# Graph network, last pass: where the sums of the oldest group stand in TensorE's step

**Profile.** The page is one execution under the profiler, slowest core; times in us unless marked ns, Lnnn a source line. Parts: engine busy times, 40 slices in busy tenths (PEclk is TensorE's granted clock), DMA queues, the critical chain, the costliest instruction groups (busy, mean ns, idle before and its releaser), DMA issues.

```text
span 6008.2 us, 96893 instructions
## 1 busy us (share of the span) xinstructions
PE 3871.8 (64%) x21445; PEld 3362.4 (56%) x21446; DVE 3446.9 (57%) x8266; ACT 2802.7 (47%) x7344; POOL 3492.7 (58%) x3527
## 2 busy tenths in 40 slices
PE   4544444443166565566677777777767888887886
PEld 4444444443155455455555555555657777777776
DVE  3444444446343333334756666666657777777778
ACT  3555555556331111111455555555535555555555
POOL 4666666664546666664266666666246666666662
PEclk7677777776577777777878888887879888898988
DMA  6555555553222222222111111111046556655552
GB/s 176 172 169 169 169 169 168 168 170 111 76 79 66 66 68 67 67 67 53 32 50 46 46 47 45 46 46 45 21 131 178 175 174 175 176 176 173 175 177 86
DMA packets 532878, 671.20 MB, mean 112 GB/s; under 512 B 114521, under 2 KB 364991, under 8 KB 532642
## 3 DMA queue, kind: packets, MB, share of 16 engines
q0 software_dynamic: 138064, 341.31, 20.7%
q1 hardware_dynamic: 392290, 327.49, 18.0%
q10 hardware_dynamic: 2416, 1.18, 0.1%
HBM read 524.32 MB, written 85.91 MB: 102 GB/s over the span
## 4 chain that ended last, share of the span: by engine, by line
PE 26%; another core or an unknown queue 26%; issue 19%; DVE 18%; DVEq 6%; ACT 4%; DMA 1%; SPq 0%; ACTq 0%; POOL 0%; POOLq 0%
DVE acc L1068 11%; PE banks L1045 10%; DVEq L1073 3%; PE banks L1700 2%; PE banks L1470 2%; PE banks L1634 2%; PE banks L1155 2%; DVEq L1068 2%; PE banks L1631 1%; PE banks L1697 1%; PE banks L1439 1%; PE banks L1452 1%; PE banks L514 1%; ACT e_apart L1135 1%
## 5 line engine op out<-in xcount | busy, mean ns | idle before, releaser
L1068 DVE TENSOR_TENSOR acc<-acc,banks 128x256 f32 (+1 forms) x3520 | 1351.6, 384 | 2034.7 <-remote 1314.6
L979 POOL DMA_INDIRECT e_rows<-fsv_t,e_index x820 | 916.3, 1117 | 468.5 <-issue 212.1
L979 POOL DMA_INDIRECT e_rows<-kv_t,e_index x820 | 774.8, 945 | 503.4 <-issue 308.0
L979 POOL DMA_INDIRECT e_rows<-x_t,e_index x792 | 747.1, 943 | 498.2 <-issue 222.4
L979 POOL DMA_INDIRECT acc<-up_t,e_index x800 | 759.0, 949 | 464.6 <-issue 239.2
L1155 PE MATMUL banks<-acc,e_sel_t 128*128 x1760 | 389.7, 393 | 719.6 <-ACT e_sel_t L1141 652.6
L1045 PE MATMUL banks<-e_rows,acc 128*128 x1760 | 551.3, 468 | 425.2 <-DVE acc L1000 339.5
L1155 PEld LDWEIGHTS banks<-acc,e_sel_t 128*128 128x128 f32 x1760 | 345.7, 293 | 749.6 <-issue 748.9
L1045 PEld LDWEIGHTS banks<-e_rows,acc 128*128 128x128 f32 x1760 | 400.2, 239 | 506.1 <-issue 442.5
L1301 ACT ACTIVATE e_rows<-banks,e_rows 128x128 f32<-128x128 f32 x832 | 229.6, 378 | 954.6 <-remote 645.4
L1018 ACT ACTIVATE e_away<-node_iota,local 128x128 f32<-128x128 f32 x1760 | 555.7, 387 | 3.2 <-issue 2.9
(11 more groups left out here) (233 smaller groups left out, 7591.1 us busy)
## 6 DMA issues: line engine op xcount, KB each, us to landing
e_near<-near_d SPq DMA_DIRECT2D x220, 258.0 KB
sel_d<-e_sel_t SPq DMA_DIRECT2D x220, 256.0 KB
e_sel_t<-sel_d SPq DMA_DIRECT2D x220, 256.0 KB
e_far<-acc SPq DMA_DIRECT2D x880, 64.0 KB
e_resets<-reset_d SPq DMA_DIRECT2D x220, 128.0 KB
acc<-in_attr_rows SPq DMA_DIRECT2D x207, 128.0 KB
e_rows<-kv_t,e_index POOLq DMA_INDIRECT x820
e_rows<-fsv_t,e_index POOLq DMA_INDIRECT x820
```

The costliest lines, as they stand in the source:

```text
L979: G.indirect_dma_start(out=self.rows[:, u, i, 0:self.width], out_offset=None, in_=self.table, in_offset=bass.IndirectOffsetOnAxis(ap=index ...
L1068: V.tensor_tensor(to, to, bank[n_bank][:, col:col + self.sums].unsqueeze(1), ALU.add).then_inc(self.s_added[i], 1)
```

**Timings so far.**

| | before |
|---|---|
| time, median of 3 (lowest to highest) | 5999.59 us (5998.94 to 6003.56) |
| profiled execution, its own time | 6009.99 us |
| its span | 6008.2 us |
| PE / VectorE / ScalarE / GpSimd busy in the span | 64% / 57% / 47% / 58% |
| the last pass in the span | about 4,450 to 5,960 us |

**Computes.**

```python
f_src = feat @ W_src.T + b_src            # likewise f_dst, f_v; 128 channels
a = f_src[src] + f_dst[dst]
e = jnp.where(a >= 0, a, 0.2 * a)
ex = jnp.exp(e - seg_max(e, dst)[dst])
sa = ex / segment_sum(ex, dst)[dst]
rst = segment_sum(f_v[src] * sa, dst)
```

**Modification.** In the list of the last pass's stages, `sums` moves ahead of the other two of TensorE's stages. Nothing else is changed.

```diff
             ps.run([(0, gather), (0, load_far), (1, load_resets),
-                    (4, below_top), (1, both_ends), (5, sums),
+                    (5, sums), (4, below_top), (1, both_ends),
                     (5, distance), (2, take), (4, shrinks), (5, at_zero), (4, exps),
                     (3, leaky), (6, scaled), (5, message), (6, ps.add(0, s_scaled)), (3, forward), (6, ps.add(1)),
                     (3, backward), (6, ps.add(2)), (6, ps.add(3))])
```

**After the run.** Change in run time: +5.1%.

| | before | after |
|---|---|---|
| time, median of 8 (lowest to highest) | 6002.66 us (5998.94 to 6009.98) | 6306.24 us (6295.69 to 6322.39) |
| ratio (95% interval) | | 1.0507 (1.0494 to 1.0520) |
| span of the profiled execution | 6008.2 us | 6307.1 us |

What follows compares the result with a forecast made beforehand. TensorE bounded the last pass before; after, a one-step loop through TensorE and ScalarE, 7.1 us at full clock, 7.8 at the mixed clock, taken as 7.5. 1.0 us times 220 groups, about 220 us, gave 6220 us, range 6100 to 6340.

Steps and rivals of the forecast that it cites:

- The loop: Last pass after the change: sums, differences and ScalarE's stretch in series within one step, 7.1 us at full clock.
- The step of before: Last pass before the change: 920 matmuls in 150 us read as 23 steps of 6.52 us.
- TensorE's "issue" time: Most of a step's time in which TensorE is not busy; some would hide in the new waits, so 7.5 us.
- the term for the clock: TensorE's matmuls in the last pass: at the present mix of clocks 3.12 us become 3.8, the whole 7.8.
- VectorE's product fits beside it: Last pass: VectorE's product runs beside the series through TensorE and ScalarE; no time was added for it.
- The way to the other side: TensorE lags until ScalarE's work is done, and earlier-freed rows end GpSimd's 50 us wait: 5950 us; chance of faster 0.04.
- The rival: Follow-up forecast: sums at the head of the step, by the seam, cost by themselves, 6050 us or more; no chance given.

**Why the prediction held in direction and came out short in size.**

**The main cause.** The kernel took 1.0507 times as long because the sums of a group came to stand right behind that group's differences and the both-ends matmuls. They need the group's selection matrix, the last thing that ScalarE makes in a step, and ScalarE begins that step with the exponentials, which wait for the differences. So TensorE and ScalarE, which had worked side by side, took turns. The number that shows it: with the selection matrix alone made a step earlier and the change left in, the ratio fell from 1.0507 to 1.0169, and the same edit without the change gave 0.9994. A further copy of 0.58 us per step on ScalarE raised the ratio with the change from 1.0507 to 1.0774, about 159 us, and left it at 1.0006 without.

**The loop.** The prediction built it from sums 1.79, differences 1.33, ScalarE's 3.79 and 0.2 us of handing over: 7.1 us at full clock. Undisturbed steps took 7.25, and 61% of all steps were such. This term was right but for 0.15 us: after a wait the sums took 2.05 us instead of 1.79, and handing over 0.09 instead of 0.2.

**The step that was mis-sized: what disturbances add.** For the clock the prediction stretched its 3.12 us of matmuls to 3.8, which made the loop 7.8 us; it then took 7.5, because some of TensorE's "issue" time would hide in the new waits. Those 7.8 us held no "issue" time that could hide, so the deduction had no ground. The mean step was 8.17 us: 3.95 of sums and differences, 4.12 of ScalarE and 0.10 of handing over. So the term for the clock was nearly right (3.8 against 3.95). The 0.3 us taken off were wrong, and ScalarE's stops, 0.34 us in the mean step, were put at nothing.

One error went the other way. The step of before was read as 6.52 us in a stretch of 150 us; over 900 us it was 6.74. From 6.74, 7.5 us would have made a loss of 167 us instead of the 220 that were forecast, and 304 were measured. That the forecast came as near as it did is in part luck.

**Why the disturbances now count.** TensorE's idle time fell from 305 us over all its stages to 0.0 on all but the sums, and the granted clock rose on average, from 0.88 to 0.92. But what remained fell wholly on the loop: a low clock in the sums and the differences makes a step 8.9 us instead of 7.25, and once every ten steps ScalarE stopped for about 3.1 us. Before the change ScalarE had room: a further copy in every step cost nothing there. And a late step was caught up: between 4,600 and 5,900 us each of the 61 steps of 8.5 to 12 us was followed by one of 4.0 to 5.1. After the change there was no catching up, as no step was under 7.25 us.

**"VectorE's product fits beside it."** With the change it does: the product ended 2.0 us before the sums began (5133.46 against 5135.48 us). But it was the next link. With the selection matrix made a step earlier the sums began 0.10 to 0.31 us after the product's end in every step, and 1.7% of loss remained. So there the pass runs in the shorter loop through VectorE; the same earlier matrix cost nothing where the sums were one group older. No run took the product's wait away by itself, and how that remainder divides between that loop's own length, low clock and TensorE's lost chance to catch up is open.

**The way to the other side.** That rows freed a group earlier would end GpSimd's 50 us of waiting for TensorE did not come about: its wait for the sums grew to 661 us, as the sums themselves now waited for ScalarE. That TensorE would lag enough to hide ScalarE's step failed, since ScalarE starts that step only when TensorE has finished the differences.

**The rival.** That the new place in the list costs something by itself is ruled out: with the sums first but of the group one older, the kernel took 0.9996 of the time before.

**The clock behind a wait.** Behind a wait of 5.9 us the granted clock was 0.59 over the step's matmuls, a mean of stretches at 1.2 and at 2.4 GHz. The Trainium skill, "TensorE: Matmul & The Clock Gate", section "Part 1: The HAM clock gate (the "warmup" mystery)", says that the half rate is the default and that activity releases it. The trace agrees with the direction there.

**What to carry to other kernels.**

In a software pipeline like this one the place of a stage in an engine's list is a lag: moving it from the end of the step to its head, at the same lag, makes it one group younger. Before such a move, follow the group from the stage's producer back to the same engine: if producer and consumer come to stand in one step, write down the loop through all engines and add up whole steps of the engines in it, since each works in its own order. And where a stage must come early, see whether what it needs can come earlier too: here that took back two thirds of the loss, and a loop through the next engine then showed.

**What the runs showed of the hardware.**

After the change ScalarE stopped once in 81 to 82 us, ten steps, always ahead of the same copy, the second of its stages behind the branch of the loop: in 18 of the 19 rounds between 4,600 and 6,200 us for 3.0 to 3.2 us, in the other for 2.3. The Trainium skill, "Runtime: NRT & Kernel Launch", section "Instruction fetch mechanics", says that a taken branch to instructions that are not at hand costs a fetch. That the stop comes once a round, behind the branch, fits it, but no run here changed the branch. With one more copy on ScalarE in each step and the same branch, the wait at that place was only 0 to 1.6 us, and what shortened it is open.

The clock was no function of one wait's length: after two waits of 2.54 us each it was 0.73 in one step and 1.00 in another. With all waits lengthened to 3.02 us by the added copy it was low in 103 of 182 steps, which mostly took 9.4 instead of 7.7 us; two neighbouring steps had 0.65 and 1.00.
